# The order of TensorE's work in the attention stage of a decoder layer: from a pattern of one step to one of four

### Which function is being tuned?

```python
scores = jnp.einsum('cbqh,cbkh->cbqk', q, k) / scale
attn = jax.nn.softmax(scores, axis=-1)
o = jnp.einsum('cbqk,cbkh->cbqh', attn, v)
```

### What was edited?

TensorE's program for a slot is now written over four steps. The shifted scores and the units come in another interleaving. Three of four value products stay whole; the fourth (that of two steps before the group) is issued in two blocks of 256 columns, with two shifted scores, a unit, and parts of others between them. Value products trail the scores by up to two steps. ScalarE takes its cells in the same new order (in odd steps the two tiles of a pair are exchanged), and moves a slot's output out of PSUM behind the cell 8 of the next slot, where it was cell 4. In SyncE's program the store of the second maxima stands ahead of the loads of the outputs and reciprocals. Score banks, pairs and probability buffers are as many as before.

```diff
+    EVACUATE_AFTER = 8
...
+                if not (last and k == 3):
+                    sp.wait_ge(split, s * 2 + 4)
+                    store_max(sp, ops, (k + 1) % 4, 1)
                 if k % 2 == 0 and not (first and k == 0):
                     load_pair(sp, norm, us_scr, it * 2 + (k - 2) // 2)
                 if k % 2 == 1 and not (first and k == 1):
                     load_recips(sp, norm, r_scr, it * 2 + (k - 3) // 2)
-                if not (last and k == 3):
-                    sp.wait_ge(split, s * 2 + 4)
-                    store_max(sp, ops, (k + 1) % 4, 1)
...
+            def value_half(s, k, n, half):
+
+                if half == 0:
+                    pe.wait_ge(exp_done, s * (STEPS * TILES) + n * TILES + TILES + RING)
+                cols = slice(half * (HALF // 2), (half + 1) * (HALF // 2))
+                for j in range(TILES):
+                    kt = n // 2 + QT // 2 * ((n + j) % 2)
+                    mm = nc.tensor.matmul(pv_bank[32 * j:32 * j + 32, cols], vop[k % 2][:, j // 2 * QT + kt, :],
+                                          probs[n % DEEP][:, j, cols], start=False, stop=False, skip_group_check=True)
+                if half == 1:
+                    mm.then_inc(pv_step, 1)
...
-                for n in range(STEPS):
-                    for half in range(2):
-                        unit = 2 * n + half
...
-                            s2(k, n, j, last, ready)
-                    if n == 1:
-                        pe.wait_ge(v_ready, s + 1)
-
-                        pe.wait_ge(pv_out, s + 1)
-                    if n > 0:
-                        pv(s, k, n - 1)
...
+                for n in range(0, STEPS, 4):
+                    t, u = n * TILES, 2 * n
+                    shifted(it, k, t, last)
+                    shifted(it, k, t + 1, last)
+                    half_at(n - 2, 0)
+                    shifted(it, k, t + 2, last)
+                    unit(it, k, u, 1, last)
+                    shifted(it, k, t + 3, last)
+                    shifted(it, k, t + 4, last)
+                    unit(it, k, u + 1, 1, last)
+                    half_at(n - 2, 1)
+                    shifted(it, k, t + 5, last)
+                    shifted(it, k, t + 6, last)
+                    shifted(it, k, t + 7, last)
+                    unit(it, k, u + 2, 0, last)
+                    values_at(n - 1)
+                    shifted(it, k, t + 8, last)
+                    unit(it, k, u + 3, 1, last)
+                    shifted(it, k, t + 9, last)
+                    shifted(it, k, t + 10, last)
+                    unit(it, k, u + 4, 1, last)
+                    shifted(it, k, t + 11, last)
+                    values_at(n)
+                    shifted(it, k, t + 12, last)
+                    unit(it, k, u + 5, 1, last)
+                    shifted(it, k, t + 13, last)
+                    shifted(it, k, t + 14, last)
+                    unit(it, k, u + 6, 1, last)
+                    values_at(n + 1)
+                    shifted(it, k, t + 15, last)
+                    unit(it, k, u + 7, 0, last)
...
-                            if n == 1 and j == 0 and not (first and k == 0):
+                            if t == EVACUATE_AFTER and not (first and k == 0):
                                 evacuate(s - 1, (k - 1) % 4, it * 2 + (k - 1) // 2)
```

More of the change, by code:

```diff
@@ L444, in load_taps, with score_bank @@
                 .then_inc(taps_in, DMA)
-        def score_bank(k, n, j, last):
-            wide = (k * STEPS + n - WIDE_FROM) * TILES + j
+        def score_bank(k, t, last):
+            cell = k * (STEPS * TILES) + t
+            wide = cell - WIDE_FROM * TILES
             if last and wide >= 0:
                 return wide_bank[wide % (2 * RING)]
-            return s2_bank[(k * (STEPS * TILES) + n * TILES + j) % RING]
+            return s2_bank[cell % RING]
         @block.sync
@@ L529, in _, with shifted @@
             pe.wait_ge(v_out, 4 + PROJECTED // 3)
[L531 to L534, removed]
+            def shifted(it, k, t, last):
+                n, c = t // TILES, t % TILES
+                j = c ^ n % 2
+                r = slice(LANE * (t % 2), LANE * (t % 2) + ROWS_SHIFT)
+                cell = k * (STEPS * TILES) + t
+                wide = cell - WIDE_FROM * TILES
+                if n == 0 and c % 2 == 0:
+                    pe.wait_ge(max_in[k][j // 2], (it + 1) * MAXES + DMA)
                 if last and RING <= wide < 2 * RING:
@@ L538, in s2, with unit, values @@
                 elif last and wide >= 2 * RING:
-                    pe.wait_ge(exp_done, ready - RING)
+                    pe.wait_ge(exp_done, it * 4 * (STEPS * TILES) + cell + 1 - RING)
                 else:
-                    pe.wait_ge(exp_done, ready)
-                nc.tensor.matmul(score_bank(i, n, j, last), kop[i][r, j // 2, n // 2 * P:(n // 2 + 1) * P],
-                                 qop[i][r, j // 2, j % 2 * HALF:(j % 2 + 1) * HALF],
+                    pe.wait_ge(exp_done, it * 4 * (STEPS * TILES) + cell + (2 if cell < 2 else 1))
+                nc.tensor.matmul(score_bank(k, t, last), kop[k][r, j // 2, n // 2 * P:(n // 2 + 1) * P],
+                                 qop[k][r, j // 2, j % 2 * HALF:(j % 2 + 1) * HALF],
                                  start=True, stop=True).then_inc(s2_full, 1)
-            def pv(s, k, n):
+            def unit(it, k, u, lane, last):
+                s = it * 4 + k
+                ahead = k + 1 if u < QT else k + 2
+                if last and ahead >= 4:
+                    return
+                if u == QT:
+                    pe.wait_ge(op_in[ahead % 4], (it + ahead // 4 + 1) * OPS)
+                pe.wait_ge(maxed, s * 16 + u + LEAD - 1)
+                b, t = 1 - u // QT, u % QT
+                score_lane(nc, mem, ops, ahead % 4, b, t, lane)
+                score_lane(nc, mem, ops, ahead % 4, b, t, 1 - lane).then_inc(s1_full, 1)
+            def values(s, k, n):
+                if n == 0:
+                    pe.wait_ge(v_ready, s + 1)
+                    pe.wait_ge(pv_out, s + 1)
                 pe.wait_ge(exp_done, s * (STEPS * TILES) + n * TILES + TILES + RING)
@@ L555, in slot @@
             def slot(it, k, first=False, last=False):
                 s = it * 4 + k
-                for n in range(STEPS):
-                    for half in range(2):
-                        unit = 2 * n + half
[L560 to L574, removed]
-                            s2(k, n, j, last, ready)
-                    if n == 1:
-                        pe.wait_ge(v_ready, s + 1)
-                        pe.wait_ge(pv_out, s + 1)
-                    if n > 0:
-                        pv(s, k, n - 1)
-                    elif not (first and k == 0):
-                        pv(s - 1, (k - 1) % 4, STEPS - 1)
@@ new lines, in values_at, with half_at @@
+                def values_at(n):
+                    if n >= 0:
+                        values(s, k, n)
+                    elif not (first and k == 0):
+                        values(s - 1, (k - 1) % 4, STEPS + n)
+                def half_at(n, half):
+                    if n >= 0:
+                        value_half(s, k, n, half)
+                    elif not (first and k == 0):
+                        value_half(s - 1, (k - 1) % 4, STEPS + n, half)
+                for n in range(0, STEPS, 4):
[29 more added lines that the diff above has]
+                    unit(it, k, u + 7, 0, last)
@@ L591, in _ @@
                 slot(LAST, k, last=True)
-            pv(LAST * 4 + 3, 3, STEPS - 1)
+            for n in range(STEPS - 2, STEPS):
+                values(LAST * 4 + 3, 3, n)
         @block.scalar
@@ L613, in slots @@
                         act.wait_ge(pv_step, s * STEPS + n + 1)
-                        for j in range(TILES):
-                            act.wait_ge(s2_full, s * (STEPS * TILES) + n * TILES + j + 1)
-                            nc.scalar.activation(probs[n % DEEP][:, j, :], score_bank(k, n, j, last), ACT.Exp,
+                        for c in range(TILES):
+                            t = n * TILES + c
+                            act.wait_ge(s2_full, s * (STEPS * TILES) + t + 1)
+                            nc.scalar.activation(probs[n % DEEP][:, c ^ n % 2, :], score_bank(k, t, last), ACT.Exp,
                                                  scale=SCALE).then_inc(exp_done, 1)
-                            if n == 1 and j == 0 and not (first and k == 0):
+                            if t == EVACUATE_AFTER and not (first and k == 0):
                                 evacuate(s - 1, (k - 1) % 4, it * 2 + (k - 1) // 2)
```

### Where does the old version spend its time?

How to read it: one execution, slowest core, us unless ns; L and a number is a source line. 1 busy time by engine, 2 the same in 40 slices (tenths; PEclk the granted TensorE clock), 3 DMA queues, 4 the chain that set the end, 5 groups by cost and what they waited for, 6 DMA issues and landing times.

```text
span 2122.5 us, 39702 instructions
## 1 busy us (share of the span) xinstructions
PE 2067.2 (97%) x11249; PEld 1165.3 (55%) x11264; DVE 1659.3 (78%) x1727; ACT 1314.4 (62%) x2429; POOL 491.5 (23%) x878
## 2 busy tenths in 40 slices
PE   9999999999999999999999999999999999988996
PEld 4788775444444444444444444444444387767874
DVE  4333356888899999999999998999898576886687
ACT  0112113778888888888888888888888742454344
POOL 0000001121212221221122122212121371465245
PEclk9999998999999999999999999999999999999997
DMA  4456735555575665664665646655647578773672
GB/s 164 139 159 155 186 112 109 84 123 137 100 139 120 108 136 97 131 143 95 135 128 101 141 103 123 137 99 126 138 99 179 182 267 306 278 254 124 222 262 101
DMA packets 214414, 315.25 MB, mean 149 GB/s; under 512 B 105424, under 2 KB 121808, under 8 KB 202064
## 3 DMA queue, kind: packets, MB, share of 16 engines
q1 hardware_dynamic: 214352, 314.47, 58.9%
HBM read 211.06 MB, written 101.19 MB: 147 GB/s over the span
## 4 chain that ended last, share of the span: by engine, by line
PE 86%; DVE 6%; ACT 2%; SPq 2%; DMA 2%; issue 1%; POOL 1%; DVEq 0%; POOLq 0%; ACTq 0%
PE psum L542 26%; PE psum L551 23%; PE psum L187 22%; PE psum L223 11%; PE psum L88 2%; DVE stats L1392 1%; ACT probs L616 1%; DVE y L1517 1%; PE psum L1312 1%; DVE gates L1491 1%; DVE gates L1488 1%; SPq L208 1%; ACT gates L1241 1%; DVE y L1422 0%; DMA x_block<-in_x_t_dram 0%
## 5 line engine op out<-in xcount | busy, mean ns | idle before, releaser
L230 DVE TENSOR_REDUCE neg_max<-psum 128x1 f32<-128x1024 f32 x1024 | 1206.0, 1220 | 135.2 <-PE psum L223 135.0
L616 ACT ACTIVATE probs<-psum 128x512 f32<-128x512 f32 x2048 | 1065.3, 606 | 273.5 <-PE psum L542 269.3
L542 PE MATMUL psum<-q_op,k_op 50*128 50x512 f32 x2048 | 750.3, 449 | 3.9 <-ACT probs L616 1.4
L542 PEld LDWEIGHTS psum<-q_op,k_op 50*128 50x128 f32 x2048 | 353.6, 191 | 580.2 <-ACT probs L616 565.3
L223 PE MATMUL psum<-k_op,q_op 48*128 48x512 f32 x2048 | 620.2, 479 | 1.0 <-DVE neg_max L230 1.0
L551 PE MATMUL psum<-probs,v_op 128*32 128x512 f32 x4096 | 548.1, 607 | 5.8 <-ACT probs L616 2.9
L223 PEld LDWEIGHTS psum<-k_op,q_op 48*128 48x128 f32 x2048 | 389.0, 315 | 21.1 <-issue 4.4
L187 PE MATMUL psum<-x_wino,conv_w 128*128 128x512 f32 x1152 | 276.0, 395 | 1.0 <-DMA conv_w<-conv_w_parts_dram 1.0
L187 PEld LDWEIGHTS psum<-x_wino,conv_w 128*128 128x128 f32 x1152 | 214.4, 188 | 47.0 <-issue 1.3
L241 POOL CAST neg_max_parts<-neg_max 128x8 fp32r<-128x8 f32 x128 | 24.5, 191 | 887.8 <-DVE neg_max L230 887.8
L551 PEld LDWEIGHTS psum<-probs,v_op 128*32 128x32 f32 x4096 | 82.5, 108 | 136.8 <-ACT probs L616 70.0
(11 more groups left out here) (103 smaller groups left out, 1629.8 us busy)
## 6 DMA issues: line engine op xcount, KB each, us to landing
q_op<-qk_parts_dram SPq DMA_DIRECT2D x384, 128.0 KB, 4.1
conv_w<-conv_w_parts_dram SPq DMA_DIRECT2D x32, 1536.0 KB, 6.9
qk_parts_dram<-qk_parts SPq DMA_DIRECT2D x128, 256.0 KB, 3.2
k_op<-qk_parts_dram SPq DMA_DIRECT2D x384, 64.0 KB, 4.0
conv_w_parts_dram<-conv_w_parts SPq DMA_DIRECT2D x16, 1536.0 KB, 6.1
attended_dram<-out SPq DMA_DIRECT2D x64, 256.0 KB, 2.2
attended_parts_dram<-o_parts SPq DMA_DIRECT2D x128, 128.0 KB, 2.5
gates<-in_ctx_dram SPq DMA_DIRECT2D x32, 512.0 KB, 7.7
```

The source lines that it names most:

```text
L230: nc.vector.tensor_reduce(ops["max"][b][:, t:t + 1], mem["pair"][t % 2][:], AX_X, ALU.max, negate=True).then_inc(ops["maxed"], 1)
L542: nc.tensor.matmul(score_bank(i, n, j, last), kop[i][r, j // 2, n // 2 * P:(n // 2 + 1) * P], qop[i][r, j // 2, j % 2 * HALF:(j % 2 + 1) * ...
L616: nc.scalar.activation(probs[n % DEEP][:, j, :], score_bank(k, n, j, last), ACT.Exp, scale=SCALE).then_inc(exp_done, 1)
```

### How long did it take before?

| what | before |
| --- | --- |
| time, median of 3 runs | 2127.49 us |
| time, lowest and highest | 2122.95 and 2129.62 us |
| span of the profiled execution | 2122.5 us |
| TensorE busy, whole span | 2067.2 us (97%) |
| VectorE busy, whole span | 1659.3 us (78%) |
| ScalarE busy, whole span | 1314.4 us (62%) |
| between 600 and 1100 us: TensorE, VectorE, ScalarE busy | 499.26, 451.94, 405.47 us |
| granted TensorE clock between 600 and 1100 us | 1.00 |

### What happened to the run time?

The edit saved 1.8% of the run time.

| | before | after |
| --- | --- | --- |
| time, median | 2125.22 us (4 runs) | 2088.28 us (4 runs) |
| ratio of the times | | 0.9824, 95% interval 0.9800 to 0.9848 |
| span of the profiled execution | 2122.5 us | 2086.2 us |
| first exponential to the last output out of PSUM | 343.56 to 1692.81 us: 1349.3 us | 340.24 to 1656.14 us: 1315.9 us |
| reductions between 600 and 1500 us | 687 | 703 |

The kernel is 37 us faster. One of the four runs after took 2136.04 us at a mean granted clock of 0.958 (0.986 to 0.989 in the others); like four of the ten runs with the store put back further down (2159 to 2250 us) it is slow and left out of the ratio. The two ends in the fourth row are the start of the first exponential and the end of the last copy. So the attention is 33 us shorter, and the rest of the 36 us between the spans lies ahead of it.

A forecast was written before the change was run, and what follows sets the result against it. TensorE's chain bounds the attention, 10.44 us per four steps, with VectorE's 9.44 as floor; with some bubbles 9.85 us a group was expected, 0.6 x 128 = 75 us less, about 2052 us, 8 in 10 between 2010 and 2105.

The forecast's parts named there:

- What bounds the kernel: In the attention, work runs through TensorE alone, 2.61 us a step; ScalarE stands for 0.55, VectorE for about 0.25.
- The limit of the gain: In the attention, at most VectorE's idle time: four steps from 10.44 to 9.44 us, 128 us in all.
- TensorE's own time in the new order: Per attention group, 16 pairs of 0.24, 4.1 for values, some 1.0 for five edges: 8.9 to 9.4 us.
- The added block: In TensorE's value products, a fifth block adds one pair of edges between lanes and whole array, perhaps 0.2 us a group.
- The store moves nothing: In SyncE's program, the store of the maxima lies microseconds ahead of its reader and should move nothing.
- The rival of a slower time: In the attention, in-order waits idle VectorE and ScalarE in turn: 10.7 us a group, 2160 us; chance of slower 0.08.

### Why was the prediction right in its direction and too large by half?

**The main cause.** The order of TensorE's work makes the kernel faster because scores wait less for exponentials, and in these runs it did so only with the store of the second maxima in its new place. With the store in that place in all four, the kernels took these times; beside each stands the length of a group of four steps, from the reductions between 600 and 1500 us, where the granted clock was 1.00 in all four:

| | exponentials full | exponentials on half the columns |
| --- | --- | --- |
| old order, store moved | 2118.4 us; 10.48 us a group | 2044.8 us; 9.99 us a group |
| new order (the change) | 2088.3 us; 10.24 us a group | 2054.2 us; 9.94 us a group |

Halving the exponentials leaves TensorE's and VectorE's work as it was, so each line's difference is what full exponentials cost that order. By the groups it is 0.49 us in the old order and 0.30 us in the new one: of the 0.24 us gained a group, 0.19 are waits for exponentials that are gone and 0.05 the order by itself, 31 us in 128 groups. By the times the costs are 74 and 34 us; the new order takes back 40 us and seems 9 us dearer by itself, which leaves 30. The steady groups do not show those 9 us, and the mean granted clock was 0.979 to 0.988 in the four runs of the new order with halved exponentials, against 0.989 to 0.991 in those of the old one, so they are not shown to be the order's own. The store alone gives 6 us in the old order (2124.4 to 2118.4), none of it in the steady groups (10.48 us with and without). Together that is 36 of the 37 us measured. Without the store's new place the new order gains nothing: put back, the kernel takes 1.0042 times the kernel before (1.0008 to 1.0077). The later copy of a slot's output was not tried apart; in the new order the slot's last value product stands behind score 7 of the next slot, so the copy can't come as early as it did.

**What bounds the kernel: right.** The prediction said that TensorE's chain in the attention sets the time, that whole value products starve VectorE and ScalarE, and that the last score of a step waits for an exponential that started late. The chain after shows only one of five stretches that still ends on such a lone score (0.49 us), where before each of four steps did (0.48 us).

**The limit of the gain: too generous.** It took VectorE's 2.36 us a step (9.44 a group) as the floor. With the exponentials halved a group still takes 9.99 us in the old order and 9.94 in the new one. TensorE and VectorE hold each other there: units wait for reductions (0.35 us instead of 0.23 for a pair), and VectorE still stands 47.7 and 51.6 us of 900. So in these two orders about 0.5 of 10.48 us was to be had from shorter waits for exponentials, not 1.0; whether another order could come nearer to 9.44 no run shows.

**TensorE's own time in the new order: the term that missed.** By hand the prediction had 8.9 to 9.4 us for 16 pairs, the values and five edges, and with some bubbles expected 9.85 us a group; measured are 10.24 us on average (10.48 before), a gain of 0.24 where 0.6 was expected. It counted pairs as if every score and unit found a partner. In the chain they don't: six of the sixteen scores run alone, so that the five stretches hold 19 links and not 16. A lone score takes as long as a pair (0.23 us where nothing holds it), so that is about 0.7 us more. The edges came out as counted, five of about 0.19 us. Waits add about 0.45 us: one pair takes 0.44 us, and one stretch is the old one unchanged, with its lone score of 0.49 us. So the group in the chain takes 10.07 us, 0.2 more than expected. Two more costs were not in the sum, and by estimate they make up the other 0.2. Where a slot's output is moved out of PSUM, in every second group, the group takes longer by 0.2 us, 0.1 on average; that is read from VectorE's timeline of the changed kernel (start, length, work, idle before it), where the same reduction of three groups in a row restarts 10.29 and 10.05 us apart:

```profile
1042.03 7.09 DVE L230 TENSOR_REDUCE neg_max<-psum 128x1 f32<-128x1024 f32 x6 [0.26 <-PE psum L223]
...
1052.32 7.11 DVE L230 TENSOR_REDUCE neg_max<-psum 128x1 f32<-128x1024 f32 x6 [0.49 <-PE psum L223]
...
1062.37 5.98 DVE L230 TENSOR_REDUCE neg_max<-psum 128x1 f32<-128x1024 f32 x5 [0.26 <-PE psum L223]
```

And at the start of each loop of four slots a condition that both kernels have (`2 if cell < 2`) makes the first two scores wait for the exponential two cells before instead of three, as the count of the three banks starts anew. The old order met that behind a value product, when the exponentials were done; the new one issues those scores right behind the last of the loop before. The chain of the changed kernel there:

```profile
1002.14 0.45 PE psum L549
1002.60 0.02 issue
1002.62 0.61 ACT probs L672
1003.22 0.04 issue
1003.27 0.50 PE psum L549
```

This is 1.62 us, where elsewhere the same place takes 0.90, so about 0.7 us; over 15 starts it would be some 10 us, or 0.08 us a group, an estimate from this one place that no run isolated.

**The added block: right in sign, and worth it.** The prediction counted 0.2 us a group for a fifth block. It does cost an edge, but with the fourth product whole, at the place of its second block, the kernel took 2136.1 us, 48 us more, since six scores between two whole products ran out of banks and had to wait for an exponential: the stretch from the first of three whole products to the third took 5.73 us, where the changed kernel takes 5.30. Another place for a whole product was not tried.

**The store moves nothing: wrong.** The prediction read the slack of the kernel before and kept it for the new one. There TensorE waits for these maxima once, 0.7 us in all; but in the changed kernel with the store put back it waited up to 3.5 us, and the time rose from 2088 to about 2133 us. The new order moves outputs out of PSUM four exponentials later, and the store stood behind loads that wait for those outputs: in a slot of that kernel it was issued 4.25 us behind the output's store (1010.92 and 1015.17 us), where the changed kernel issues it 0.46 us behind (1016.46 and 1016.92). So it came too late.

**The rival of a slower time** (in-order waits that make a group 10.7 us, 2160 us) did not come in the change. With the product whole it nearly does: a group takes 10.65 us there (676 reductions in 900 us), and the kernel 2136 us. The slower time with the store put back has another cause, the late maxima.

### What carries over to other kernels?

When an in-order engine feeds two others from few buffers, look for the place where its chain has a lone product ahead of a long one: that product waits for the slowest reader, and small pieces of long work between short ones can win more than their edges cost, as the two blocks do here (48 us). Before counting slack of a transfer as safe, redo it for the new pace: a faster loop moves the consumer earlier, a later producer moves the data later, and both meet in one queue. And when an experiment gives half of what a theory says, look in its trace for a second wait that took the place of the first; in the old order with the exponentials halved, the store in its old place hid 66 us (2110.8 against 2044.8 us).

### What did the runs show of the hardware that was not expected?

A short wait of TensorE was followed by a loss far larger than the wait. With the store put back in the new order, TensorE stood once for 3.47 us for the stored row maxima, in the profiled execution of 2174.6 us. The score behind that wait, with the idle time before it in brackets; then a stretch behind it, with the busy time of TensorE, its weight loads, VectorE, ScalarE and GpSimd, granted clock, DMA share and GB/s:

```profile
498.18 0.78 PE L549 MATMUL psum<-q_op,k_op 50*128 50x512 f32 x1 [3.47 <-DMA q_op<-neg_max_parts]
```

```profile
500.00:660.00 160.00, 159.74 (x678) 62.43 (x677) 90.06 (x79) 81.22 (x157) 21.35 (x37) 0.50 0.38 82
```

The granted clock was 1.00 between 480 and 490 us and 0.50 from 500 to 660 us, that is 1.2 GHz instead of 2.4. VectorE made 76 reductions in these 160 us, where the changed kernel, at 1.00, made 126: 0.60 of the pace. What kept the clock down so long is not shown.

The same in a milder form: in the old order with exponentials on half the columns and the store not moved, TensorE waited 33.2 us in all for the maxima, at most 3.3 us at a time; moving the store made the kernel 66 us faster, and the mean granted clock went from 0.970 to 0.980 in the runs to 0.989 to 0.991. In the 40 us from 440 us on, in which the longest of these waits fell, it was 0.91, where the 40 us before had 1.00: part of it ran at 1.2 GHz. The Trainium skill states in TensorE: Matmul & The Clock Gate, Part 1, that the throttled clock is the default and activity lifts it; the runs agree as far as the clock is lower in the runs with these waits. In the 160 us above, though, the profile counts TensorE busy for 159.74 us (pipelined products count as busy) and the clock stayed at 0.50.

How the 66 us divide was not measured. By estimate, a mean clock lower by 0.014 (0.976 and 0.990) puts 0.028 of 2110 us, some 60 us, at the lower level, and at 0.60 of the pace 24 us of them are lost. With the 33 us of waits that is 57 of the 66 us.
